# Layer 1's output by pairs of quarters, the last sampling beside three images, and statistics moved into layer 0

## What was changed

Three edits. (1) `first_stats` takes image 0 alone; the statistics of images 1 to 3 are computed inside layer 0 of image 0, with three more input tiles and, in three of each four quarters, four VectorE operations. (2) Layer 1's output is made by pairs of quarters, the second quarter of a pair on partitions 64 to 111 and up: two products fill 128 partitions, two fill 64 each; the residual and the stored tile have the same layout, and the residual is loaded and the output stored in two transfers. (3) The sampling of the last image is spread over layer 3 of images 0, 1 and 2, a third in each; in a strip, four of the twelve parts of a group of three strips are done, and GpSimd gathers four units ahead across the end of a layer. Layer 3 of image 3 alone is left without sampling.

```diff
-                with sp.Fori(0, env.B) as b, sp.Fori(0, S // 2) as u:
+                with sp.Fori(0, S // 2) as u:
                     for k in range(2):
-                        sp.wait_ge(used, b * S + u * 2 + k + CREDIT - 1)
-                        sp.dma_start(x[k][:], planes(src, b, 0, CP, (u * 2 + k) * SROWS + 1, SROWS)).then_inc(loaded[k], 16)
+                        sp.wait_ge(used, u * 2 + k + CREDIT - 1)
+                        sp.dma_start(x[k][:], planes(src, 0, 0, CP, (u * 2 + k) * SROWS + 1, SROWS)).then_inc(loaded[k], 16)
 ...
+            others = [sb(f"others{i}", [CP, SROWS, WP]) for i in range(B - 1)]
+            names = ["loaded0", "loaded1", "used"] + [f"loaded{i}" for i in range(2, B - 1)]
+            o0, o1, others_used, *more_loaded = semaphores(env, "st", names)
+            others_loaded = [o0, o1, *more_loaded]
 ...
+                    if more and stats is not None:
+                        for i, t in enumerate(others):
+                            sp.wait_ge(others_used, CREDIT + S + s * (B - 1) + i + 1)
+                            sp.sem_inc(turn, 1)
+                            sp.dma_start(t[:], planes(src, i + 1, 0, CP, (s + 1) * SROWS + 1, SROWS)).then_inc(others_loaded[i], 16)
 ...
+                    if stats is not None and front and k % 4 < B - 1:
+                        i, s = k % 4, u * 2 + k // 4
+                        dve.wait_ge(others_loaded[i], (s + loads_before[i] + 1) * 16)
+                        for q in range(NQ):
+                            bn = dve.bn_stats(stats[:, ds((i + 1) * 4 * S + s * NQ + q, 1), :].rearrange("p e k -> p (e k)"),
+                                              others[i][:, QROWS * q:QROWS * (q + 1), 1:1 + W])
+                        bn.then_inc(others_used, 1)
 ...
-    CHAIN = (0, 0, 0, 0, 1, 3, 3, 2, 1, 1, 0, 1, 1, 1, 3, 1)
-    OUT = {0: (1, 2, 0, 3), 1: (1, 3, 0, 2), 2: (1, 3, 2, 3), 7: (0, 0, 0, 3), 12: (0, 1, 0, 3)}
-    RES = {1: (1, 2), 3: (1, 3), 8: (0, 0), 13: (0, 1)}
+    CHAIN = (0, 0, 0, 0, 1, 3, 1, 2, 3, 1, 1, 0, 0, 1, 3, 2)
+    PAIR = 64 + CP
+    NP = 2
+    OUT = {0: (1, 1, 0, 1), 1: (1, 1, 1, 3), 7: (0, 0, 0, 2), 12: (0, 0, 2, 3)}
+    RES = {2: (1, 1), 13: (0, 0)}
 ...
-        x, xr, out = sb("x", [CP, SROWS, WP]), sb("xr", [CP, SROWS, WP]), sb("out", [CP, SROWS, WP])
+        x, xr, out = sb("x", [CP, SROWS, WP]), sb("xr", [128, 2, QROWS, WP]), sb("out", [128, 2, QROWS, WP])
 ...
+                def both(t, rows):
+                    v = rows.rearrange("p (h q y) x -> p q h y x", q=2, y=QROWS)
+                    return [(t[64 * q:64 * q + CP, :, :, :], v[:, q]) for q in range(2)]
 ...
+                    for t, rows in both(out, planes(dst, b, 0, CP, s * SROWS, SROWS)):
+                        sp.dma_start(rows, t).then_inc(stored, 16)
 ...
-                        if half and t in (9, 15):
-                            pe.wait_ge(res_ready, o * NQ + (1 if t == 9 else 2) if back else m * NQ)
-                            if not back:
-                                boxes.bank_free(pe, *(before(half) if t == 9 else (*half, 0)))
-                            boxes.turn(pe, *half, t // 12, p_y)
+                        if half and t in (6, 15):
+                            if t == 6:
+                                pe.wait_ge(res_ready, o * NP)
+                                if not tail:
+                                    boxes.bank_free(pe, *before(half))
+                            else:
+                                pe.wait_ge(res_ready, o * NP + 1 if back else o * NP)
+                                if not back:
+                                    boxes.bank_free(pe, *half, 0)
+                            boxes.turn(pe, *half, t // 15, p_y)
 ...
-                            late, q, lo, hi = OUT[t]
+                            late, h, lo, hi = OUT[t]
                             s, i = (l, 1 - par) if late else (o, par)
                             if lo == 0:
                                 pe.wait_ge(mul_ready, (s + 1) * 5)
-                                pe.wait_ge(res_ready, s * NQ + q)
-                                if boxes and (t == 0 or t == 7 and not tail):
+                                pe.wait_ge(res_ready, s * NP + h)
+                                if boxes and t == 0:
                                     boxes.bank_free(pe, *before(half))
-                                if half and t == 12:
+                                if half and t == 7:
                                     boxes.bank_free(pe, *half, 0)
-                            parts = ((wo[:, q % 2, :], g_a[i][q // 2][:]), (wo[:, 2 + q, :], g_e[i][:]),
-                                     (wo[0:112, 6, :], g_d[:, q // 2, q % 2 * QPX:(q % 2 + 1) * QPX]))
                             for k in range(lo, hi):
-                                mm = pe.matmul(p_y[0:WIDE, :], *parts[k], start=(k == 0), stop=(k == 2))
+                                if k == 0:
+                                    pe.matmul(p_y[:], wo[:, 0:2, :].rearrange("p q c -> p (q c)"), g_a[i][h][:], start=True, stop=False)
+                                if k == 1:
+                                    pe.matmul(p_y[:], wo[:, 2 + 2 * h:4 + 2 * h, :].rearrange("p q c -> p (q c)"), g_e[i][:], start=False, stop=False)
+                                if k == 2:
+                                    for q in range(2):
+                                        mm = pe.matmul(p_y[64 * q:64 * q + 64, :], wo[0:112, 6, :], g_d[:, h, q * QPX:(q + 1) * QPX], start=False, stop=True)
 ...
-                            late, q = RES[t]
+                            late, h = RES[t]
                             s = l if late else o
-                            dve.wait_ge(y_ready, s * NQ + q + 1)
-                            if q == 0:
-                                dve.wait_ge(xr_loaded, (s - 1) * 16)
-                                dve.wait_ge(stored, s * 16)
-                            rows = out[:, QROWS * q:QROWS * (q + 1), 1:1 + W]
-                            dve.tensor_tensor(rows, p_y[0:CP, :].rearrange("p (y x) -> p y x", x=W),
-                                              xr[:, QROWS * q:QROWS * (q + 1), 1:1 + W], ALU.add).then_inc(res_ready, 1)
-                            dve.wait_ge(res_ready, s * NQ + q + 1)
-                            for r in range(QROWS):
-                                dve.bn_stats(env.stats[:, ds((s - 2 - b * S1) * SROWS + (QROWS * q + r), 1), :].rearrange("p e k -> p (e k)"),
-                                             out[:, QROWS * q + r, 1:1 + W]).then_inc(stats_done, 1)
+                            dve.wait_ge(y_ready, s * NP + h + 1)
+                            if h == 0:
+                                dve.wait_ge(xr_loaded, (s - 1) * 32)
+                                dve.wait_ge(stored, s * 32)
+                            dve.tensor_tensor(out[0:PAIR, h, :, 1:1 + W], p_y[0:PAIR, :].rearrange("p (y x) -> p y x", x=W),
+                                              xr[0:PAIR, h, :, 1:1 + W], ALU.add).then_inc(res_ready, 1)
+                            dve.wait_ge(res_ready, s * NP + h + 1)
+                            for q in range(2):
+                                for r in range(QROWS):
+                                    dve.bn_stats(env.stats[:, ds((s - 2 - b * S1) * SROWS + (QROWS * (2 * h + q) + r), 1), :].rearrange("p e k -> p (e k)"),
+                                                 out[64 * q:64 * q + CP, h, r, 1:1 + W]).then_inc(stats_done, 1)
 ...
+    def gather_unit(self, pool, v, at):
+        slot, j = divmod(at, 2)
+        q = at % self.nb
+        pool.wait_ge(self.idx_loaded[slot], (self.listed[slot] + v + 1) * 16)
+        pool.sem_inc(self.turn_sem, 1)
+        pool.wait_ge(self.used, self.n0 + v * (2 * self.ni) + at - self.nb + 1)
+        pool.sem_inc(self.turn_sem, 1)
+        for t in range(4):
+            for c in range(4):
+                col = (j * 4 + t) * 4 + c
+                pool.indirect_dma_start(out=self.got[q][:, t, c * REC:(c + 1) * REC], out_offset=None, in_=self.flat,
+                                        in_offset=bass.IndirectOffsetOnAxis(ap=self.idx[slot][:, col:col + 1], axis=0)
+                                        ).then_inc(self.gathered[q][t // 2], 16)
 ...
+    def part(self, dve, e, i, j, k):
+        if k == 0:
+            for h in range(2):
+                self.weigh(dve, e, i, j, h)
+        if k == 1:
+            self.halve(dve, e, i, j)
+        if k == 2:
+            self.finish(dve, e, i, j)
 ...
+        PER = 6
+        LEAD, TURNS = 2, (S - 8) // PER
 ...
+        def group(v, r):
+            g, third = divmod(b * S + r, 3)
+            return v * 2 + g, third
+        def part(v, r, k):
+            e, third = group(v, r)
+            u, what = divmod(4 * third + k, 3)
+            return e, u // 2, u % 2, what
+        def turned(v, r):
+            e, third = group(v, r - 1)
```

(112 more changed lines are left out.)

53 lines of the change are left out of this document (30 added, 23 removed).

## The computation

```python
def _gn(v, G=16, eps=1e-5):          # mean and variance of an image's groups of 3 channels
    ...
# layer 0: 1x1 conv, 3x3 depthwise conv, q and k multiplied in the spectrum of 8x8 patches,
#          layer norm, times v, 1x1 conv
x = x + _L0_conv_ref(_gn(x), ...)
# layer 1: w_in, mask in the spectrum of 8x8 patches, 3x3 depthwise conv, gelu(x1) * x2, w_out
...
    g = jax.nn.gelu(x1, approximate=False) * x2
    return jnp.einsum('oc,bchw->bohw', w_out, g)      # 144 channels to 48
x = x + _L1_conv_ref(_gn(x), ...)
# layer 2: summed-area table, two 3x3 convs give a box for each pixel; four corners of the box
#          are sampled bilinearly
...
    return (A + D - Bt - Ct) / area
x = x + _L2_conv_ref(_gn(x), ...)
# layer 3: 1x1 conv, 3x3 depthwise conv, gelu(x1) * x2, w_out, mask in the spectrum of patches
x = x + _L3_conv_ref(_gn(x), ...)
```

## Where the time went without the edit

| what | us |
|---|---|
| time, median of 3 runs | 31423.8 (31347.19 to 31425.83) |
| profiled execution | 31408.18, span 31406.3 |
| first statistics, first start to last start | 44.6 to 552.4 |
| first product of layer 0, image 0 | 584.0 |
| first product of layer 1, image 0 | 2573.7 |
| layer 3 of images 0 and 1 with the sampling, from | 25964.9 |
| layer 3 of images 2 and 3 alone, from about | 29350 and 30350 |

### Profiler output for the unedited kernel

One profiled execution on the slowest core, in us unless ns is written; L12 is line 12 of the kernel. 1 busy time (PEld: TensorE's weight loads), 2 busy tenths in 40 slices (PEclk: granted clock), 3 DMA queues, 4 the chain that ended last, 5 costly groups with the idle time before them and its releaser, 6 DMA issues. The chain is left out here.

```text
span 31406.3 us, 426389 instructions
## 1 busy us (share of the span) xinstructions
PE 26337.0 (84%) x148532; PEld 17165.7 (55%) x148532; DVE 15977.7 (51%) x24232; ACT 7045.3 (22%) x13095; POOL 9350.1 (30%) x8560
## 2 busy tenths in 40 slices
PE   2999998777789988777799988777899896767899
PEld 1775556555644455565544465555444564545677
DVE  5334554444456655444466654444566655555433
ACT  0333331122222211222222211222222111111222
POOL 0000000233344420333344402333444207778200
PEclk9999998888889988888899888888889898888999
DMA  2210003333322224333222233333222245555333
GB/s 89 40 39 18 20 19 94 90 69 70 69 55 60 63 64 114 69 71 70 59 62 61 60 87 94 70 70 70 55 61 61 58 116 115 120 112 124 85 75 73
DMA packets 834826, 2254.24 MB, mean 72 GB/s; under 512 B 255632, under 2 KB 507284, under 8 KB 709208
## 3 DMA queue, kind: packets, MB, share of 16 engines
q1 hardware_dynamic: 413856, 1309.70, 18.1%
q0 software_dynamic: 419840, 928.94, 11.7%
HBM read 1860.62 MB, written 385.13 MB: 72 GB/s over the span
## 5 line engine op out<-in xcount | busy, mean ns | idle before, releaser
L1628 POOL DMA_INDIRECT e_got<-table,e_idx x8192 | 9061.7, 1106 | 10643.2 <-DVE e_box L1667 7923.2
L1032 DVE TENSOR_TENSOR b_ym<-b_p_f,b_mask 128x304 f32<-128x304 f32 x2112 | 1001.1, 474 | 3669.6 <-PE b_p_f L864 2216.5
L283 PE MATMUL d_p<-d_xs,d_ws 125*96 125x512 f32 x9216 | 2560.1, 422 | 210.2 <-issue 156.7
L1046 DVE SCALAR_TENSOR_TENSOR b_acc<-b_z,b_dwc,b_acc 112x1024 f32<-112x1024 f32 x2112 | 2630.7, 1277 | 0.0
L495 PE MATMUL a_p_qk<-a_wst,a_stack 125*128 125x192 f32 x12288 | 2482.0, 339 | 82.6 <-issue 46.2
L975 ACT ACTIVATE b_ys<-b_p_in 128x304 f32<-128x304 f32 x2112 | 896.3, 424 | 7217.5 <-PE b_p_in L912 5048.6
L887 PE MATMUL b_p_conv<-b_z,b_diag_a 64*64 64x512 f32 x19008 | 2417.0, 605 | 32.1 <-issue 24.2
L665 DVE RECIPROCAL a_rs<-a_sd 128x4 f32<-128x4 f32 x512 | 89.8, 175 | 4321.8 <-ACT a_sd L596 4307.5
L1653 DVE TENSOR_TENSOR e_got<-e_got,e_wt 128x1536 f32<-128x1536 f32 x1024 | 1767.3, 1744 | 856.7 <-DMA e_got<-table,e_idx 564.2
L495 PEld LDWEIGHTS a_p_qk<-a_wst,a_stack 125*128 125x128 f32 x12288 | 2073.9, 195 | 171.6 <-ACT a_qh L603 83.3
L871 PEld LDWEIGHTS b_p_z<-const,b_ym 128*66 128x66 f32 (+2 forms) x12672 | 1712.5, 176 | 493.6 <-issue 110.6
(11 more groups left out here) (271 smaller groups left out, 41466.8 us busy)
## 6 DMA issues: line engine op xcount, KB each, us to landing
e_got<-table,e_idx POOLq DMA_INDIRECT x8192
a_stack<-in_xp SPq DMA_DIRECT2D x256, 387.0 KB
c_stack<-planes SPq DMA_DIRECT2D x256, 387.0 KB
d_stack<-planes SPq DMA_DIRECT2D x256, 387.0 KB
table<-i_acc SPq DMA_DIRECT2D x256, 384.0 KB, 2.3
b_x<-planes SPq DMA_DIRECT2D x132, 395.1 KB
b_xr<-planes SPq DMA_DIRECT2D x132, 395.1 KB
planes<-b_out SPq DMA_DIRECT2D x132, 395.1 KB
```

The costliest lines, as they stand in the source:

```text
L283: pe.matmul(out, ws[i][:, dx, lo:hi], xs[j][:, r0:r0 + QROWS, dx:dx + W], start=(dx == i == j == 0), stop=False)
L1032: dve.tensor_tensor(ym[k % 2][:], p_f[:, 0:NC], mask[:], ALU.mult).then_inc(masked, 1)
L1046: dve.scalar_tensor_tensor(out=a, in0=rows, scalar=dwc[0:M[D], D, k:k + 1], in1=a, op0=ALU.mult, op1=ALU.add).then_inc(chain, 1)
L1628: pool.indirect_dma_start(out=self.got[q][:, t, c * REC:(c + 1) * REC], out_offset=None, in_=self.flat, in_offset=bass.IndirectOffsetOnAxi ...
```

## On the chip

New time over old: 0.9671, so faster.

The changed kernel takes 30,369 us (median of 8 runs, 30,340 to 30,430) against 31,412 us for the kernel before in the same runs: ratio 0.9671, 95% interval 0.9659 to 0.9684. It is faster by about 1,043 us. About 1,820 were forecast, and the time lies above the stated range.

What follows compares the result with a forecast made beforehand. The prediction took TensorE as the limit in layer 1, with or without sampling, and GpSimd's issuing of gathers beside the last sampling. 31,424 - 350 - 650 - 800 gave about 29,620 us; it predicted 29,600, range 29,200 to 30,050.

Steps and rivals of the forecast that it cites:

- layer 1 by pairs: Layer 1, four images: fewer output products cut TensorE work by 620 to 940 us, with or without sampling; 650 counted.
- the lower end of the sum: Layer 1: 620 us of TensorE saved over 132 strips, a strip's products falling from 14.2 to 9.5 us without overlap.
- Layer 3: Layer 3 with the last sampling spread: 5,440 us becomes 3,600 for three images plus 1,025 for the last, gain about 800.
- Statistics: Start and layer 0: three fewer images remove about 380 us, 30 charged for added VectorE operations, gain 350.
- The way to the other side: Layer 3 strips beside sampling keep 1,695 us per image, layer 1 turns removed products into waits: about 31,750 us; slower 0.03.

## Afterwards

### Why the prediction was wrong

Forecast was 29,600 us (a gain of about 1,820); measured were 30,369 (1,043). The direction held; two terms of the sum did not, and the larger miss was one of mechanism: that TensorE's work sets the length of layer 1 also where GpSimd gathers beside it.

- **Where it was wrong most: layer 1 by pairs, 650 us expected of four images, with TensorE as the limit with the sampling beside it or without.** Image 0, with no sampling beside it, gained 176 us (2,287 to 2,112). Images 1 to 3 gained nothing (8,462 to 8,470). With layer 1 put back to single quarters and the rest of the change kept, the kernel took 30,359 us, so the pairs are worth nothing that the whole kernel shows. The main cause is GpSimd's bursts of 16 gathers: in the later part of a burst TensorE's products come a few at a time, VectorE and ScalarE stand idle behind products that end late, and the clock is halved on top. With two of each sixteen gathers left, layer 1 of images 1 to 3 took 2,352 to 2,354 us by quarters and 2,186 to 2,197 by pairs, a gain of 155 to 168 an image; with all gathers it took about 2,820 either way. TensorE "busy 1,884 of 2,000 us" was read as work; part of it was products that came slowly and at the half clock. The other fourteen gathers of each burst cost layer 1 467 us an image by quarters and 631 by pairs.
- **The clock did not start it, but by an estimate it took back most of the gain.** Averaged over the bursts in layer 1 of images 1 to 3 of the kernel before, 74 TensorE instructions started from 4 to 14 us behind a burst's first gather, and 92 with two of sixteen gathers left, at a granted clock of 0.99 in both: gathers thin out the products by themselves. In the changed kernel it was 55 against 93, and the clock in that stretch was 0.89 against 0.99. Over the whole of layer 1 the clock fell from 0.90 to 0.85. The length of the layer times its clock, as an estimate of its length at the whole clock, went from about 2,530 us an image to 2,390, 140 less, and with two of sixteen gathers from 2,280 to 2,110, 170 less. So most of the removed work was saved, and was given back by more time at the half clock (1.2 and not 2.4 GHz). Why the clock fell earlier in a burst after the change, by the changed order of work in a strip or by the fewer products, no run separates. The half clock also returns slowly: in one strip, once the burst had ended, 25 instructions took 5 us.
- **The size of the pairs was right by luck.** A product was priced at two instructions of 592 ns, the recorded duration. Instructions overlap: of the kernel before, in order of time (start, length, engine, line, operation):

```profile
10040.41 1.02 PE L934 MATMUL b_p_y<-b_g_a,b_wo 128*66 128x512 f32 x2
10041.27 1.02 PE L934 MATMUL b_p_y<-b_g_e,b_wo 128*66 128x512 f32 x2
10042.13 1.02 PE L934 MATMUL b_p_y<-b_g_d,b_wo 112*66 112x512 f32 x2
10042.99 0.68 PE L912 MATMUL b_p_in<-b_w,b_xt 66*128 66x304 f32 x2
```

From start to start a product costs 0.86 us, so a strip's twelve were 10.3 us and not 14.2. After the change two 64-wide products take 1.0 us together, that is, they run side by side:

```profile
9556.59 1.08 PE L980 MATMUL b_p_y<-b_g_d,b_wo 112*64 112x512 f32 x4
9557.60 0.78 PE L953 MATMUL b_p_in<-b_w,b_xt 66*128 66x304 f32 x2
```

A strip's eight then cost 5.5 us (four of 0.86, two couples of 1.0). 4.8 us less on 33 strips are 160 an image, near the 155 to 176 measured without full bursts. The price was too high, the overlap was left out of the lower end of the sum, and the two errors met at 650 for four images.
- **Layer 3: 800 expected, 580 measured.** That GpSimd's issuing sets the pace beside the last sampling was the premise, and 3,600 us were allowed for three images; they took 3,839. GpSimd was busy 2,794 us for its 2,048 gathers, 1.364 us each, and 662 us in between: 1.69 us a gather, where 1.62 were counted from before (with some 110 us of waits for others taken in for 1,539 gathers), and it waited 297 us for VectorE besides. But its issuing is no mere floor under TensorE's work, which was how the sum took it. With two of sixteen gathers the three images took 3,197 us, so the other fourteen cost 641, where the sum had 3,075 for TensorE and 525 above it. And with VectorE's sampling work cut to slivers, so that a gather took 1.010 us, the stage took 4,349: no shorter with faster gathers, but longer. GpSimd then waited 1,530 us for VectorE; its own pace was not the limit. Why that run was longer stays open.
- **Statistics: 350 expected, 382 measured.** The first product of layer 0 came at 184.7 us and not 584.0, and layer 0 of image 0 grew by 18 us, where 30 were charged. This step held.
- **What else was weighed.** The way to the other side was that a strip beside the last sampling keeps its time, 1,695 us an image, and that layer 1 turns the removed products into waits on its one bank. The first did not happen: 1,280 us an image. Of the second only the outcome came, no gain in layer 1 beside the sampling; the first product of a pair waited for VectorE to free the bank for 1.4 us in the whole kernel.

What stays open is how the gather instructions hold up TensorE. With a quarter of each row's bytes the kernel took 30,492 us, no less, and with an eighth of the rows 32,351, more; the number and spacing of the instructions are left. Whether the same gathers further apart would hold TensorE up less was not tried. The span and clock of every execution here come from the profiler, and the trace itself loses records in the bursts: in layer 1 of image 1, 118 of 621 of ScalarE's instructions there have no record of their semaphore update at their end, and outside none of 606. Whether the recording has a part in the hold-up, no run shows.

### What to carry to other kernels

Before a TensorE saving is booked in a stage where GpSimd gathers, look at a few strips in windows of 5 us: if products thin out while GpSimd issues, the bursts help to set the stage's length, and TensorE's busy share there is not all work. Thinning the gathers in both kernels tells in two runs what an edit is worth with and without them. Compare the granted clock too: a stage that keeps its length at a lower clock has lost there what it saved. Price a product by the distance of starts, not by its recorded duration.

### What the runs showed of the hardware that was not expected

- 16 gather instructions in a row held up TensorE with all their bytes (30,369 us for the kernel), with a quarter of each row's (30,492) and with an eighth of the rows (32,351). Over the whole changed kernel seven of eight gathers cost about 5,190 us (30,369 against 25,178 with two of sixteen), while GpSimd is busy 31% of the span. The Trainium skill, "SBUF — State Buffer", section "Who interferes with whom", states that a DMA never contends with a compute engine. The run with a quarter of the bytes agrees (30,492 us, no gain). The Trainium skill says in the same section that TensorE and ScalarE never wait on anyone. Of SBUF's ports that may hold; in this kernel's time TensorE is held up all the same, with 7 instructions in 6 us late in a burst and 61 in 6 us at its start, and the measurement decides.
- In a burst a product can end long after it was issued: in layer 1 of image 1 of the changed kernel ScalarE's copy of its result began over 2 us after the start of the product's second instruction in 61 of 235 cases, and 20.6 us after it at most. Outside the bursts, and with two of sixteen gathers, that took 0.46 us at the median and never over 2.
- Gathers of 16 rows cost more time than gathers of 128 (32,351 us for the kernel against 30,369): a burst of 16 lasted 18.9 us and not 23.1, and the granted clock in layer 1 of images 1 to 3 fell to 0.81 and 0.82. Why they cost more is not shown.
- A gather took 1.364 us beside layer 3 with VectorE's sampling work and 1.010 without. The Trainium skill, "SBUF — State Buffer", section "Who interferes with whom", has GpSimd share a pair of ports with VectorE. These two numbers agree with that; no run shows that the ports are the reason, and with the shorter gathers the stage was 510 us longer.
